# A two-layer block of row recurrence and FFN: last row normalised by token, first output slice in two halves, weights split through PSUM

### What does this kernel compute?

```
B, C, H, W = 16, 128, 64, 64
def ln_c(v): ...            # over the 128 channels, eps 1e-6
def conv_layer(x):          # a ConvLSTM that walks over the 64 rows
    z_is = conv(x, W_is * mask) + b_is          # taps w-1 and w of the input row
    def step(h, c, z_row):
        z = z_row + conv(h, W_ss) + b_ss        # taps w-1, w, w+1 of the row before
        c = sigmoid(f) * c + sigmoid(i) * tanh(g)
        h = sigmoid(o) * tanh(c)
def ffn(t):                 # tokens (b, h*W + w), 128 channels
    Wx = t @ W.T;  Wx = (Wx - mean) * rsqrt(var + 1e-5) * gamma + beta   # over all 65536 tokens
    y = sigmoid(Wx_t + y @ V.T)                 # a recurrence over 4096 tokens
x = x + conv_layer(ln_c(x))
t = tokens(x);  out = t + ffn(ln(t, eps=1e-5))
```

### What does the change do?

The walk ends at t = H-1, and what the three last iterations did is written out. Row H-1 is transposed to tokens, normalised there by VectorE with the token's own mean and root, and transposed back; its hidden state is no longer split for a next row. The rows H-2 and H-1 are staged in the broadcast buffer of layer norm 1. The load of slice 0 is in three parts. The batch statistics of the rows up to H-4 are aggregated during row H-1 into one entry that takes the place of theirs. Slice 0 of wx_scratch and of the output is stored as two halves of four columns, so that each row's stores take one more transfer, and the halves are added to the output one after the other. The weights, scaled, are written by ScalarE both as fp16 into wc and as float32 into PSUM, and VectorE subtracts the one from the other; the gates 2 and 3 of them are split between the casts of row 0, and the FFN weights in rows 0 and 1. The factor of the scale is folded into the diagonal. The loops over slices on PE, ACT and DVE are unrolled.

```diff
+        late_stage = [[bc[1][:, j, h * N:(h + 1) * N] for h in range(2)] for j in range(2)]
+        by_token = diffs
+        last_yn = [hs[j].rearrange("c g n -> c (g n)")[:, 0:ROW] for j in range(2)]
...
+        last_moments = s_ps[0][:, 0:BLOCKS * 2].rearrange("c (i s) -> c i s", s=2)
+        last_ps, back_ps = [p_ps, gate_ps[0]], [gate_ps[1], gate_ps[2]]
         most_t, most_all = s_ps[0][0:5, 0:C], s_ps[1][:, 0:5]
+
+        def in_two(n):
+
+            banks = gate_ps[n], (q_ps, p_ps)[n % 2]
+            return [(first, last, bank[:, 0:(last - first) * C].rearrange("c (k o) -> c k o", o=C))
+                    for first, last, bank in ((0, 4, banks[0]), (4, MATRICES, banks[1]))]
...
+            for t in range(-LEAD, H):
                 one(t)
+
+        last_row, row_before, row_two_before = (Row(t // PERIOD, t % PERIOD) for t in (H - 1, H - 2, H - 3))
...
-        def columns(at, q, w):
-
-            rows = Q_FIRST[q + 1] - Q_FIRST[q]
-            return slices[:, bass.ds(at + Q_FIRST[q] * SC, rows * SC)].rearrange("c (h n) -> c h n", h=rows)[:, :, w * B:(w + 1) * B]
+        def columns(ws, q, w):
+
+            at, n = slot_of(ws) * SLOT, SC
+            if ws == 0:
+                at, n, w = at + w // HALF_SW * (SLOT // 2), SC // 2, w % HALF_SW
...
+            def store_x1(r):
+                sp.wait_ge(x1_done, r.count(2, 2))
+                src, row = x1[r.p].rearrange("c (s n) -> c s n", s=SLICES), r.count(1)
+                for dst, part in ((one_row(out_d, 1, SLICES, row), src[:, 1:, :]),
+                                  (halves_of_first(out_d)[:, :, row, :], x1[r.p][:, 0:SC].rearrange("c (a n) -> c a n", a=2)),
+                                  (one_row(x1_d, 0, SLICES, row), src)):
+                    sp.dma_start(dst, part).then_inc(x1_out[r.p], 16)
...
+            for half in range(2):
+                store_wx(row_two_before, half)
+            store_x1(last_row)
+            sp.wait_ge(wx_out[0], 32 * (H - 3))
+            load_slice(0, 0, H // 2, early_in)
+            for half in range(2):
+                store_wx(row_before, half, late_stage[0])
+            load_slice(0, H // 2, H - 3, early_in)
+            for half in range(2):
+                store_wx(last_row, half, late_stage[1])
...
-                load_slice(ws, 0 if ws else H - 2, H, slice_in)
+                load_slice(ws, 0 if ws else H - 3, H, slice_in)
...
+            pe.wait_ge(x1_done, 2 * H)
+            pe.wait_ge(block_done, 2 * (H - 1))
+            pe.wait_ge(var_done[2], H - 1)
+            for half in range(2):
+                for i in range(4):
+                    own = slice((4 * half + i) * C, (4 * half + i + 1) * C)
+                    ins = nc.tensor.transpose(last_ps[half][:, i * C:(i + 1) * C], x1[last_row.p][:, own], ident)
+                ins.then_inc(tr_done, 1)
+            for half in range(2):
+                for i in range(4):
+                    n = 4 * half + i
+                    pe.wait_ge(last_normed, n + 1)
+                    ins = nc.tensor.transpose(back_ps[half][:, i * C:(i + 1) * C], by_token[:, n * C:(n + 1) * C], ident)
+                ins.then_inc(last_back, 1)
+            pe.wait_ge(nlo_done[2], H - 1)
+            pe.wait_ge(ev_done, 2 * (H - 2))
+            for half, bank in enumerate((q_ps, gate_ps[3])):
+                ffn_product(bank, half, yn).then_inc(ffn_done, 1)
+            for half, bank in enumerate((s_ps[1], q_ps)):
+                pe.wait_ge(last_lo, half + 1)
+                if half:
+                    pe.wait_ge(ev_done, 2 * (H - 2) + 1)
+                ffn_product(bank, half, last_yn).then_inc(ffn_done, 1)
 
 
...
-                for g in GATE_ROWS:
-                    nc.scalar.activation(wc[0][:, :, g], raw_c[:, :, g], ACT.Copy, scale=rescale[:, g:g + 1]).then_inc(split_hi, 1)
+                split_gate_hi(0)
+                split_gate_hi(1)
+
+            def split_gate_hi(n):
+                g = GATE_ROWS[n]
+                nc.scalar.activation(wc[0][:, :, g], raw_c[:, :, g], ACT.Copy, scale=rescale[:, g:g + 1]).then_inc(split_hi, 1)
+                if n >= 2:
+                    act.wait_ge(weights_ready, n - 1)
+                for first, last, bank in in_two(n):
+                    nc.scalar.activation(bank, raw_c[:, first:last, g], ACT.Copy, scale=rescale[:, g:g + 1]).then_inc(split_hi, 1)
+
+            def split_ffn_weights_hi():
                 nc.scalar.activation(wf[0], raw_f, ACT.Copy, scale=rescale[:, 4:5]).then_inc(split_hi, 1)
...
+                    if t == -1:
+                        split_gate_hi(2)
...
+            act.wait_ge(normed_done[2], H - 1)
+            act.wait_ge(ffn_done, 2 * (H - 2))
+            nc.scalar.copy(yn[0], normed[2]).then_inc(nhi_done[2], 1)
+            for half in range(2):
+                act.wait_ge(last_back, half + 1)
+                nc.scalar.copy(last_yn[0][:, half * N:(half + 1) * N], back_ps[half][:, :]).then_inc(last_hi, 1)
+            for half, bank in enumerate((q_ps, gate_ps[3])):
+                act.wait_ge(ffn_done, 2 * (H - 2) + half + 1)
+                unscaled(late_stage[0][half], bank)
+            for half, bank in enumerate((s_ps[1], q_ps)):
+                act.wait_ge(ffn_done, 2 * (H - 1) + half + 1)
+                unscaled(late_stage[1][half], bank)
...
-            with act.Fori(0, SLICES) as ws:
-                here = act.snap(slot_of(ws) * SLOT)
+            for ws in range(SLICES):
                 for w in range(SW):
                     for q in range(Q):
                         act.wait_ge(z_done[q], ws * SW + (WARM + w))
-                        nc.scalar.activation(columns(here, q, w), by_row(z_ps[q][:, 0:q_columns(q)]), ACT.Sigmoid,
+                        nc.scalar.activation(columns(ws, q, w), by_row(z_ps[q][:, 0:q_columns(q)]), ACT.Sigmoid,
...
+            normalize(row_before, 2, x1[row_before.p])
+            pool.wait_ge(var_done[2], H)
+            nc.gpsimd.tensor_tensor(token[0][:, 1, 0, :], var[0][:, 1, :], halves[:, 1, :], ALU.pow).then_inc(rs_done, 1)
+            pool.wait_ge(nhi_done[2], H - 1)
+            nc.gpsimd.tensor_tensor(yn[1], normed[2], yn[0], ALU.subtract).then_inc(nlo_done[2], 1)
...
+            for a in range(2):
+                for q in range(Q):
+                    pool.wait_ge(y_done[q], WARM + (a + 1) * HALF_SW)
+                at = slot_of(0) * SLOT + a * SLOT // 2
+                add_to_output(halves_of_first(out_d)[:, a, :, :], slices[:, at:at + SLOT // 2], slice_out[0])
+            for ws in range(1, SLICES):
...
-                step(nc.vector.reciprocal(rescale, most_all), prep, PREP_MOST + 9)
-                nc.vector.tensor_scalar(rescale, rescale, WEIGHT_SCALE, None, ALU.mult).then_inc(prep, 1)
-                nc.vector.tensor_scalar(unscale, most_all, 1.0 / (WEIGHT_SCALE * OPERAND_SCALE), None, ALU.mult)
+                nc.vector.tensor_scalar(unscale, most_all, 1.0 / OPERAND_SCALE, None, ALU.mult)
+                nc.vector.reciprocal(rescale, most_all).then_inc(prep, 1)
                 dve.wait_ge(prep, PREP_SCALES)
                 for n, g in enumerate(GATE_ROWS):
-                    dve.wait_ge(split_hi, n + 1)
-                    nc.vector.scalar_tensor_tensor(wc[1][:, :, g], raw_c[:, :, g], rescale[:, g:g + 1], wc[0][:, :, g],
-                                                   ALU.mult, ALU.subtract).then_inc(weights_ready, 1)
-                dve.wait_ge(split_hi, 5)
+                    dve.wait_ge(split_hi, 3 * n + 3)
+                    for first, last, bank in in_two(n):
+                        ins = nc.vector.tensor_tensor(wc[1][:, first:last, g], bank, wc[0][:, first:last, g], ALU.subtract)
+                    ins.then_inc(weights_ready, 1)
+
+            def split_ffn_weights():
+
+                dve.wait_ge(split_hi, 13)
...
+                if t < H - 1:
+                    difference_of_h(r, g, t)
+                else:
+                    dve.wait_ge(h_done, r.count(2, g + 1))
...
+            def gather_rows():
+
+                dve.wait_ge(bn_done, 2 * (H - 3))
+                step(nc.vector.bn_aggr(bn, bn_parts[:, 0:2 * (H - 3), :].rearrange("c r s -> c (r s)")), bn_step, 1)
+                entry = bn_parts[:, 2 * (H - 3) - 1, :].rearrange("c (p k) -> c p k", p=2)
+                count = (H - 3) * ROW / 2
+                nc.vector.memset(entry[:, :, 0], count)
+                for p in range(2):
+                    nc.vector.tensor_copy(entry[:, p, 1:2], bn[:, 0:1])
+                    ins = nc.vector.tensor_scalar(entry[:, p, 2:3], bn[:, 1:2], count, None, ALU.mult)
+                ins.then_inc(bn_step, 1)
...
+            for part in range(2):
+                dve.wait_ge(tr_done, 2 * (H - 1) + part + 1)
+                ins = block_stats(last_row, 2, last_ps[part], 4 * part)
+            step(ins, block_done, 2 * H - 1)
+            token_stats(last_row, 2, 0, 16 * (H + 2), last_moments)
+            for part in range(2):
```

(70 more changed lines are left out.)

148 lines of the change are left out of this document (89 added, 59 removed).

### Where does the old version spend its time?

The page is one execution under the profiler, slowest core; times in us unless marked ns, Lnnn a source line. Parts: engine busy times, 40 slices in busy tenths (PEclk is TensorE's granted clock), DMA queues, the critical chain, the costliest instruction groups (busy, mean ns, idle before and its releaser), DMA issues.

```text
span 1781.9 us, 38247 instructions
## 1 busy us (share of the span) xinstructions
PE 1629.2 (91%) x13823; PEld 1414.8 (79%) x13823; DVE 1241.3 (70%) x4013; ACT 1288.2 (72%) x2242; POOL 1306.6 (73%) x594
## 2 busy tenths in 40 slices
PE   2999999999999999999999999999999998397760
PEld 1888888888888888888888888888888887285650
DVE  8777777777777777777777777777777766496760
ACT  3777777777777777777777777777777776396760
POOL 6788888888888888888888888888888885200100
PEclk9999999999999999999999999999999999598885
DMA  5466666666666666666666666666666653769999
GB/s 175 167 223 223 216 210 210 210 217 223 221 203 211 205 216 223 223 219 210 209 211 214 223 218 215 206 205 212 223 223 221 212 172 117 273 160 271 202 208 196
DMA packets 318270, 373.98 MB, mean 210 GB/s; under 512 B 46480, under 2 KB 268048, under 8 KB 301072
## 3 DMA queue, kind: packets, MB, share of 16 engines
q1 hardware_dynamic: 300432, 336.69, 55.7%
q0 software_dynamic: 16512, 33.55, 10.4%
q10 hardware_dynamic: 1152, 1.45, 0.2%
HBM read 223.75 MB, written 135.32 MB: 202 GB/s over the span
## 4 chain that ended last, share of the span: by engine, by line
PE 87%; DMA 4%; DVE 4%; ACT 1%; issue 1%; POOL 0%; ACTq 0%; DVEq 0%; POOLq 0%; SPq 0%
PE gate_ps L399 56%; PE s_ps L377 19%; PE q_ps L426 5%; PE gate_ps L460 4%; PE p_ps L412 3%; DMA out<-slices 2%; PE p_ps L460 1%; DMA wx_scratch<-slices 1%; DVE gate_ps L902 1%; DMA slices<-wx_scratch 1%; DVE slices L790 0%; DVE slices L798 0%; ACT slices L637 0%; DMA slices<-xt 0%; DVE extra L889 0%
## 5 line engine op out<-in xcount | busy, mean ns | idle before, releaser
L399 PE MATMUL gate_ps<-slices 128*128 128x256 f16 x9120 | 1112.5, 273 | 5.9 <-ACT gate_ps L582 4.4
L399 PEld LDWEIGHTS gate_ps<-slices 128*128 128x128 f16 x9120 | 893.3, 98 | 136.7 <-ACT gate_ps L582 7.6
L377 PE MATMUL s_ps<-slices 128*128 128x256 f16 x3048 | 418.4, 274 | 11.5 <-POOL slices L701 11.5
L669 POOL TENSOR_TENSOR slices<-slices 128x1024 f32<-128x1024 f32 x128 | 302.6, 2364 | 113.3 <-DMA slices<-stats_scratch 113.2
L593 ACT ACTIVATE gate_ps<-gate_ps,extra 128x512 f32<-128x512 f32 x384 | 287.5, 749 | 131.1 <-PE gate_ps L399 131.1
L377 PEld LDWEIGHTS s_ps<-slices 128*128 128x128 f16 x3048 | 299.1, 98 | 47.3 <-issue 11.6
L671 POOL TENSOR_TENSOR slices<-slices 128x1024 f32<-128x1024 f32 x128 | 302.4, 2363 | 10.0
L582 ACT COPY gate_ps<-s_ps 128x512 f32<-128x512 f32 x512 | 287.8, 562 | 2.0 <-PE s_ps L377 1.9
L664 POOL TENSOR_TENSOR slices<-slices 128x16 f32<-128x16 f32 x67 | 194.4, 2902 | 112.4 <-DVE slices L810 112.4
L826 DVE TENSOR_TENSOR gate_ps<-gate_ps,extra 128x512 f32<-128x512 f32 x128 | 89.6, 700 | 153.8 <-ACT gate_ps L593 153.8
L821 DVE TENSOR_TENSOR extra<-gate_ps,extra 128x512 f32<-128x512 f32 x128 | 88.5, 692 | 122.3 <-ACT gate_ps L593 122.1
(11 more groups left out here) (94 smaller groups left out, 1931.8 us busy)
## 6 DMA issues: line engine op xcount, KB each, us to landing
slices<-stats_scratch SPq DMA_DIRECT2D x128, 1024.0 KB, 5.1
slices<-xt SPq DMA_DIRECT2D x64, 512.0 KB, 7.6
slices<-x SPq DMA_DIRECT2D x64, 512.0 KB, 3.7
out<-slices SPq DMA_DIRECT2D x64, 512.0 KB, 4.9
x_scratch<-slices SPq DMA_DIRECT2D x64, 512.0 KB, 5.8
wx_scratch<-slices SPq DMA_DIRECT2D x128, 256.0 KB, 4.7
out<-slices POOLq DMA_DIRECT2D x8, 4096.0 KB, 45.5
slices<-wx_scratch SPq DMA_DIRECT2D x4, 4096.0 KB, 13.0
```

Source lines behind the costliest of these rows:

```text
L377: last = nc.tensor.matmul(s_ps[k % 2][:, 0:HALF].rearrange("c (j b) -> c j b", b=GB), w, v, start=(n == 0), stop=(n == len(parts) - 1))
L399: last = nc.tensor.matmul(pairs(gate_ps[k][:, :], q), w, v, start=False, stop=(n == len(steps) - 1), skip_group_check=True)
L669: nc.gpsimd.tensor_tensor(normed[ln], shape(src), shape(bc[ln][:, 1, :]), ALU.subtract).then_inc(centred[ln], 1)
```

### What were the times without the change?

| what | value |
| --- | --- |
| median of three runs | 1784.7 us (1783.0 to 1785.25) |
| profiled execution, its own time | 1783.65 us |
| its span | 1781.9 us |
| TensorE busy, share of the span | 1629.2 us, 91% |
| granted clock, mean | 0.963 |
| first copy of a gate's shared sum (the rows begin) | 31.22 us |
| last statistic of row H-1 before the aggregation | 1541.54 us |
| first step of the token recurrence | 1547.52 us |
| starts of successive steps at the entry of the first slice | 1567.40, 1570.99, 1572.99 us; before it 1.70 us apart |
| GpSimd subtract and multiply of a normalisation, 128x1024, mean of one | 2.36 us each |
| VectorE, 128x512 from PSUM, mean of one | 0.70 us |
| SyncE issue of one store of Wx, after the rows | 1.31 us for wx_scratch, 0.6 to 1.1 us for the kept slices |
| first and last issue of an output add | 1585.7 and 1722.5 us |
| transfer of the output adds, eight of 4 MB | from issue to landing 25.3 to 58.3 us |

### What did the forecast say?

TensorE bounds the rows, unchanged; transfers bound the output from the first add. Start 2.5, end of rows 12.5, output 7.3 plus 1.9 less 2 sum to 22.2 us gained, so 1762.5 us; range 1753 to 1773.

### Faster or slower?

The kernel now needs 1.3% less time.

The changed kernel takes 1760.5 us (median of four, 1759.5 to 1761.4) against 1783.9 (four runs, 1782.8 to 1785.3). The ratio is 0.9868, with a 95% interval of 0.9852 to 0.9883. The forecast was 1762.5 us, in a range of 1753 to 1773.

What follows compares the result with a forecast made beforehand.

Steps and rivals of the forecast that it cites:

- the drain: Last rows up to the token recurrence: it would start near 1535 us instead of 1547.5, a gain of 12.5 us.
- The output side: From the recurrence to the end: gains of 7.3 and 1.9 us less 2 us, the end moving with the first add.
- the start: Weight splitting before the rows: rescale product gone, splits reading PSUM, first cell update about 2.5 us earlier.
- two terms of about 2 us each: In the output: 1.9 us gained by a loop entry that goes, 2 us charged for a late second slice.
- two durations counted as gone in the drain: At the end of the rows: 14.00 us of stores behind a 4 MB load, and most of a 3.63 us aggregation.
- the ten stores of the last two rows: End of the rows: about 1 us of issue each, setting the recurrence's start near 1535 us with the second early load.
- The 14.00 us store: End of the rows: the 14.00 us in which row H-2's stores stood behind a 4 MB load into the same stage go.
- The aggregation: End of the rows: most of the 3.63 us aggregation of the batch statistics goes.
- half a slice: Output: half a slice is ready four steps of 1.82 us sooner, 7.3 us.
- the loop entry: Output: the entry into a loop goes, which gives 1.9 us.
- The charge of 2 us: Output: the second slice comes about 2 us too late for the emptied queue, so 2 us are taken off.
- The feared loss: Rows: added transfers with 256-byte pieces make stores late, TensorE waits 0.5 us a row; 32 us lost, 1795 us; chance 0.03.

### Why was the prediction right, and which of its steps were not?

Measured were 1760.5 us against 1783.9, where 1762.5 was forecast. The main cause is the drain between the last row and the token recurrence: it became 13.99 us shorter, of 23.5 in all. The output side gave 7.74 us and the start 1.96. The total was forecast well in part by luck: two terms of about 2 us each were wrong and had opposite signs, and two durations counted as gone in the drain were worth little.

**The drain.** The prediction had the recurrence start 12.5 us earlier by what happens in the drain, and it measured 13.99. In the kernel before the drain had, from the first FFN product of row H-3, 14.65 us up to the root of the last row's variances, 17.84 from there to that row's FFN product, and 12.43 to the recurrence. In the changed kernel these are 10.51, 7.20 and 13.22. With the last row sent through the scratch again, and the rest as changed, they were 10.57, 16.68 and 7.04.

So the path ahead of the root gave 4.1 us. By the rows 1.9 of them lie ahead of the last row's sum of input and hidden state, where the splits of a hidden state that no row uses are gone (from the product of row H-3 to that sum 8.24 us before and 6.35 after), and 2.2 behind it: both halves are transposed into banks of their own, and the batch statistics of row H-3, 1.28 us, no longer stand ahead of the last row's. None of the three was undone alone. The root over 8 columns instead of 16 took 1.64 us instead of 2.90. The normalisation by token gave 9.5 us (16.68 to 7.20), but that came to 4.15 us of time, because the end of the drain grew from 7.04 to 13.22. With it undone the kernel still took 1764.6 us, 18.8 less than the kernel before. Of the end of the drain, 12.43 us before, 5.4 were saved there as well: by the rows the wait for a store (2.0), the early aggregation (3.3) and the second bank for the last product (1.0), less 0.9 of waiting for the last kept store.

**What fills the end of the drain.** The prediction held the ten stores of the last two rows, at about 1 us of issue each, and the second early load responsible together, with a start near 1535 us in the times of the kernel before. In those times, without the lead of 1.96 us from the start, it was 1533.5, and the last evacuation came at 1522.5 instead of near 1525. The wait was there, as forecast, but its parts were mis-sized. SyncE issued the ten stores in 7.05 us, 0.7 each. With the last row's stores issued ahead of the load, the ten took 5.67 us, the recurrence started at 1526.8, 2.7 us behind the coefficients, and the kernel took 1756.4 us. So the 1.8 MB load in front of the last row's stores cost 4.8 us of the start and 4.1 of the time (3.6 if each is compared with the kernel before on its own chip), and 2.7 of the start are left to the last row's stores. The Trainium skill, "DMA: Bandwidth & Descriptors", section "Queues, rings and completion order", says that each DMA engine takes the descriptors of one issuing queue in the order of its ring; the last kept store's 6.17 us behind the load, against 3.14 ahead of it, agree.

**The 14.00 us store.** The prediction listed as gone the 14.00 us in which a store stood behind a 4 MB load. This step failed. The evacuation that waited for that store began 2.0 us after its product was done (1536.55 and 1538.58), and with the early load dropped from the kernel before the stretch from product to recurrence shrank by just those 2.0 us, and the time by 0.9, with an interval that includes no gain. A transfer's length in a chain is not the wait that it causes; the other 12 us ran beside the last row's way through scratch and GpSimd.

**The aggregation.** It was counted among what goes, with most of its 3.63 us. With all rows aggregated in one piece at the end and the rest as changed, the recurrence started 0.03 us later, and the kernel took 1761.1 us. In the changed kernel the coefficients are ready 7.6 us before the recurrence starts, so this part of the change buys nothing there.

**The output side.** The forecast was 7.3 us for half a slice, 1.9 for the loop entry, less 2 for an emptied queue. The first step was right: half a slice is four steps of 1.82 us, and with both halves added together the kernel took 1766.8 us, 6.3 more. The loop entry was misread. The 3.59 us between two pieces of the chain spanned two steps, one of which is not among the longest pieces listed: TensorE's steps start at 1567.23, 1568.94 and 1570.99 us. The first sigmoid of slice 0 came 22.99 us after the start of the recurrence before and 22.83 after, so all that was gained up to there is 0.16: the entry itself became 0.48 us shorter (2.28 to 1.80 between the first sigmoids of two steps), and the first steps lost 0.33, as TensorE's second group of eight products took 2.12 us instead of 1.79. The remaining 0.3 us are three steps at 1.71 instead of 1.82. The charge of 2 us nearly balanced the error: from first add to end it is 196.2 us before and 196.4 after, so against the kernel before it was worth 0.2. Against the kernel with both halves added together, with 194.9 us, it was worth 1.4.

That the transfers are full from the first add to the end was read from stretches that begin at 1655 us. Behind the add of slice 1, GpSimd waits in the program for the load of slice 4, and that load for the room that slice 1 leaves. The add of slice 1 lands at 1641.61 us before and 1618.20 after, the load follows in some 12 us, and the add of slice 2 is issued at 1654.45 and 1630.91. From there to the end it is 127.5 us in both, with transfers full. So the end moved with the first add because the adds of slices 0 and 1 landed that much sooner, although the transfers were not full all the way.

**The start.** The prediction had the first cell update, and with it all rows, 2.5 us earlier. The cell update came 3.08 us earlier, as did TensorE's unbroken work, and from 90 us on 1.96 were left. With the weights split as before, both leads vanish (46.30 and 1502.58 us), and the kernel took 1761.9 us, 1.4 more. The term was mis-sized: 1.1 us went again while the clock was low and at the moved split of the FFN weights. TensorE, kernel before:

```profile
46.35 1.46 PE L399 MATMUL gate_ps<-slices 128*128 128x256 f16 x6 [1.73 <-ACT gate_ps L582]
47.60 1.49 PE L377 MATMUL s_ps<-slices 128*128 128x256 f16 x6
48.88 1.49 PE L399 MATMUL gate_ps<-slices 128*128 128x256 f16 x6
50.16 0.88 PE L377 MATMUL s_ps<-slices 128*128 128x256 f16 x6
```

Kernel after:

```profile
43.27 1.46 PE L451 MATMUL gate_ps<-slices 128*128 128x256 f16 x6 [2.24 <-ACT gate_ps L680]
44.52 1.49 PE L429 MATMUL s_ps<-slices 128*128 128x256 f16 x6
45.80 1.49 PE L451 MATMUL gate_ps<-slices 128*128 128x256 f16 x6
47.08 1.49 PE L429 MATMUL s_ps<-slices 128*128 128x256 f16 x6
48.36 2.27 PE L451 MATMUL gate_ps<-slices 128*128 128x256 f16 x18
```

Six products last 1.49 us at the lower of the two clock levels, 1.2 GHz, and 0.82 at 2.4; the granted clock of the changed kernel is 0.55 from 45 to 49 us and 1.00 from 49 to 53, after TensorE had been busy for 1.76 us of the 4 before. Before, three groups of six ran at the lower level; after, four and the start of the next. The lead over the same products had shrunk from 3.08 to 2.38 us at the next transposes (56.12 and 53.74 us). The other 0.41 us went at the second transposes (58.32 and 56.35 us for the products behind them). The chain of waits of the changed kernel:

```profile
53.63 1.32 DVE extra L921
54.95 0.81 DVE slices L926 x4
55.81 0.71 PE p_ps L464 x4
```

L921 is the split of the FFN weights, moved into row 1; the statistics come behind it, and the transposes behind those. In the run with the aggregation in one piece TensorE's work began at 43.89 us and reached the higher clock earlier, so that the first transposes came at 53.38, 0.36 sooner; the second ones still came at 55.87, behind the same split. So the lead of 2 us was set by VectorE's path through this split; the higher clock kept no more of it there.

**The feared loss.** The way to the other side was 0.5 us a row for the added transfers of 256 bytes. It did not happen: 1411.94 us before and 1411.95 after from an FFN product of row 0 to that of row H-3, though packets under 512 bytes rose from 46480 to 80784 in the whole execution. TensorE was busy for all of 1400 us in both, from 88 us on before and from 85 after.

### What carries over to other kernels?

A transfer in the chain of waits is worth only the time by which the waiting instruction starts after its other inputs are ready. When one branch into a joint wait is shortened, look at what ends last in the others: here a path became 9.5 us shorter, a load issued ahead of the last stores gave 4.8 us of that back, and moving the load behind them made the kernel 4.1 us faster. If transfers bind the end, let the first of them start earlier: here splitting only the first block in two was worth 6.3 us. And a list of the longest pieces of a chain is not the whole chain: two pieces next to each other in it need not be next to each other in time.

### What did the runs show of the hardware?

A product over 128x5 on VectorE lasted 2.20 us where its neighbours took 0.15 and 0.19. It ended at 22.74 us, with GpSimd's instruction beside it (22.71). VectorE and GpSimd, kernel before:

```profile
20.32 0.19 DVE L784 RECIPROCAL extra<-s_ps 128x5 f32<-128x5 f32 x1
20.37 2.34 POOL L669 TENSOR_TENSOR slices<-slices 128x1024 f32<-128x1024 f32 x1
...
20.54 2.20 DVE L785 TENSOR_SCALAR extra<-extra 128x5 f32<-128x5 f32 x1
22.65 0.15 DVE L786 TENSOR_SCALAR extra<-s_ps 128x5 f32<-128x5 f32 x1
...
25.21 3.07 POOL L679 TENSOR_TENSOR slices<-slices 128x1024 f32<-128x1024 f32 x1
```

GpSimd, kernel after, where VectorE subtracts with one operand from PSUM:

```profile
25.04 2.35 POOL L790 TENSOR_TENSOR slices<-slices 128x1024 f32<-128x1024 f32 x1
```

The same GpSimd instruction takes 3.07 us beside VectorE's splits from two SBUF operands and 2.35 beside those with one in PSUM, and a split 2.58 us in the median against 1.24. With the weights split as before in the changed kernel, 3.07 us and 10.20 for the four splits were back, and the product over 128x5, which the change had removed, with 2.19. The Trainium skill, "SBUF — State Buffer", section "Who interferes with whom", says that a VectorE instruction with two SBUF inputs contends with a GpSimd instruction that reads SBUF, and one with a single SBUF input outside the two-port modes does not; the splits of the two kernels agree on both.

A step of the recurrence took 1.82 us in the slices inside hardware loops and 1.71 to 1.73 unrolled, with the same matmuls, additions and sigmoids. In the loops the traces show register operations besides, of 46 ns in the median on ScalarE and 57 on VectorE, one ahead of each instruction, and none at these lines in the unrolled kernel. The loops were not put back alone, so the cause stays open.

An add of SBUF into the output in DRAM moves far less than a load at the same transfer share: in the changed kernel from 1640 to 1660 us, with only adds under way, the share is 1.13 at 203 to 208 GB/s, and in the kernel before from 1560 to 1570, while slices are loaded, 1.00 to 1.03 at 393 to 424.
